# Keeping y in DRAM for the final sum, in place of rebuilding it from the split layer norm

**Trace summary.** How to read it: one execution, slowest core, us unless ns; L and a number is a source line. 1 busy time by engine, 2 the same in 40 slices (tenths; PEclk the granted TensorE clock), 3 DMA queues, 4 the chain that set the end, 5 groups by cost and what they waited for, 6 DMA issues and landing times.

```text
span 1031.2 us, 13614 instructions
## 1 busy us (share of the span) xinstructions
PE 947.8 (92%) x4938; PEld 444.2 (43%) x4938; DVE 651.1 (63%) x950; ACT 314.7 (31%) x316; POOL 176.3 (17%) x99
## 2 busy tenths in 40 slices
PE   0689999988879869979999999999999999999998
PEld 0244444433345336434444444444444444444443
DVE  7797676996998989598634434525344355353323
ACT  3556667776734334222110110101101101011000
POOL 0024334662334658000000000000000000000000
PEclk9999999999998969989999999999999999999999
DMA  8868766555521100212210111102101111020000
GB/s 308 304 246 304 287 226 217 190 184 183 183 82 42 41 0 2 83 51 92 82 62 31 61 42 50 66 26 71 61 31 61 38 54 61 31 71 20 31 21 31
DMA packets 32499, 103.80 MB, mean 101 GB/s; under 512 B 5584, under 2 KB 5584, under 8 KB 30288
## 3 DMA queue, kind: packets, MB, share of 16 engines
q1 hardware_dynamic: 32336, 103.32, 28.5%
q0 software_dynamic: 128, 0.02, 0.1%
HBM read 86.53 MB, written 16.79 MB: 100 GB/s over the span
## 4 chain that ended last, share of the span: by engine, by line
PE 73%; DVE 17%; issue 5%; ACT 2%; DVEq 1%; POOL 1%; DMA 1%; SPq 0%; ACTq 0%; POOLq 0%
PE ps L1335 19%; PE ps L1337 19%; PE ps L1336 19%; PE ps L1191 14%; DVE XY L828 4%; DVE XY L782 4%; DVE RX L823 2%; DVE bnst L716 1%; DVE XY L764 1%; DVE RX L792 1%; DVE R L980 1%; DVE wst L973 1%; PE ps L1222 1%; POOL acc L414 1%; DMA XY<-in_x 1%
## 5 line engine op out<-in xcount | busy, mean ns | idle before, releaser
L1335 PE MATMUL ps<-XY,R 128*128 128x512 f16 x1024 | 389.7, 381 | 9.4 <-DVE R L980 7.2
L1336 PE MATMUL ps<-XY,R 128*128 128x512 f16 x1024 | 389.6, 380 | 0.0
L1337 PE MATMUL ps<-XY,R 128*128 128x512 f16 x1024 | 389.6, 380 | 0.0
L1125 DVE TENSOR_TENSOR acc<-acc,RQ 128x512 f32<-128x512 f32 x63 | 43.4, 689 | 243.9 <-ACT acc L659 243.9
L659 ACT ACTIVATE acc<-ps,rsel,osc 128x512 f32<-128x512 f32 x63 | 48.6, 777 | 473.7 <-PE ps L1337 439.5
L1335 PEld LDWEIGHTS ps<-XY,R 128*128 128x128 f16 x1024 | 100.6, 98 | 129.5 <-issue 11.3
L1337 PEld LDWEIGHTS ps<-XY,R 128*128 128x128 f16 x1024 | 100.5, 98 | 121.8 <-issue 1.8
L1336 PEld LDWEIGHTS ps<-XY,R 128*128 128x128 f16 x1024 | 100.5, 98 | 119.0 <-issue 1.7
L1191 PE MATMUL ps<-R,RQ 128*128 128x512 f16 x512 | 114.7, 383 | 13.5 <-DVE XY L764 7.9
L372 POOL PARTITION_ALL_REDUCE wst<-wst x14 | 7.8, 556 | 498.0 <-DVE wst L973 469.4
L1191 PEld LDWEIGHTS ps<-R,RQ 128*128 128x128 f16 x512 | 49.6, 99 | 78.7 <-DVE XY L764 10.8
(11 more groups left out here) (157 smaller groups left out, 858.2 us busy)
## 6 DMA issues: line engine op xcount, KB each, us to landing
RC<-in_ctx_t SPq DMA_DIRECT2D x64, 512.0 KB, 4.4
XY<-in_x SPq DMA_DIRECT2D x16, 1024.0 KB, 7.6
XY<-in_xT SPq DMA_DIRECT2D x32, 512.0 KB, 5.7
out_t<-RQ SPq DMA_DIRECT2D x64, 256.0 KB, 2.0
RC<-in_w_t SPq DMA_DIRECT2D x8, 1024.0 KB, 4.9
R<-in_w_t SPq DMA_DIRECT2D x8, 1024.0 KB, 5.9
RX<-row_stats SPq DMA_DIRECT2D x1, 2048.0 KB, 7.0
RX<-in_cent_t SPq DMA_DIRECT2D x1, 512.0 KB, 4.5
```

Of the source, the lines that this page charges most:

```text
L1335: pe.matmul(acc, w_hi[s][:, k, :], hi, start=(k == 0), stop=False)
L1336: pe.matmul(acc, w_hi[s][:, k, :], lo, start=False, stop=False)
L1337: return pe.matmul(acc, w_lo[s][:, k, :], hi, start=False, stop=(k == NK - 1))
```

**Old kernel.**

| what | value |
|---|---|
| time, median of 3 runs | 1032.48 us (1030.99 to 1033.93) |
| the profiled execution: time, span | 1033.02 us, 1031.2 us |
| PE busy | 947.8 us (92%) |
| DVE busy | 651.1 us (63%) |
| ACT busy, POOL busy | 314.7 us (31%), 176.3 us (17%) |
| DMA, mean over the span | 101 GB/s, 103.80 MB |
| read and written in DRAM | 86.53 MB, 16.79 MB |

**Reference program.**

```python
def setup_inputs():        # shapes
    x: (2, 1024, 2048) f32;  ctx_4096: (2, 2048, 2048) f32
    weight: (2048, 2048);  bias: (2048,);  centroids: (64, 2048);  assignments: (2048,) int32

def fake_quant(x, scale, zp):
    return (clip(round(x / scale + zp), 0, 255) - zp) * scale

def reference(x, ctx_4096, ...):
    # attention: y = x + fq(layernorm(x)) @ fq(ctx)
    x = x + matmul(fake_quant(layernorm(x), x1_scale, x1_zp), fake_quant(ctx_4096, x2_scale, x2_zp))
    # second layer: n = layernorm(y), rows in one list of 2048
    n = layernorm(x).reshape(-1, 2048)
    dots = softmax(n @ centroids.T / 0.1, axis=-1)
    hits = dots > 0.01
    query_sel, cluster_sel = any(hits, axis=1), any(hits, axis=0)
    row_sel = cluster_sel[assignments]
    dense = n @ weight.T + bias
    return x + where(query_sel[:, None] & row_sel[None, :], dense, 0).reshape(x.shape)
```

**Modification.** Each tile of y is stored to DRAM (16 MiB in all, 512 KB a tile) by SyncE's queue as soon as both its groups have been added, and centring a tile waits until that tile is stored. In the dense layer SyncE loads each group of y (256 KB) into its output buffer as soon as the group before in that buffer has been stored, and VectorE adds the masked dense result to it. The three VectorE operations that rebuilt y for each group go, and with them the saving of mean and deviation by GpSimd and their load.

```diff
@@ -51,7 +51,7 @@
     assert B == 2 and NK * P == D and NT * P == D and OT == NT and MT == 8 and GB == 2
-    stats_dram = nc.dram_tensor("row_stats", (2, M), F32, kind="Internal").ap()
+    y_d = nc.dram_tensor("y_kept", (B, NT, P, MB), F32, kind="Internal").ap()
     with ExitStack() as ctx:
         def sb(name, shape, dt):
@@ -100,7 +100,6 @@
         q2_b = RX[:, 2 * D * 2:].bitcast(F16).rearrange("p (s k n) -> p s k n", s=2, k=NK)
         q2 = [q2_a[:, 0], q2_a[:, 1], q2_b[:, 0], q2_b[:, 1]]
         q1T1 = R0[:, :].bitcast(F16).rearrange("p (k m) -> p k m", k=NK)
-        mean_std = RX[:, :].bitcast(F32).rearrange("p (s m) -> p s m", s=2)
         XR = 4
@@ -151,7 +150,7 @@
-        rs = sb("rs", [P, 5, MT], F32)
+        rs = sb("rs", [P, 4, MT], F32)
@@ -165,21 +164,22 @@
...
+        kept, y_in = [kept0, kept1], [y_in0, y_in1]
...
@@ -267,6 +267,14 @@
                 apart(sp, n)
                 sp.dma_start(XY[:, n, b * MB:(b + 1) * MB], xT_v[n, :, b * MB:(b + 1) * MB]).then_inc(xt_in[s], 16)
+            def keep_y(b, n, s):
+
+                wait(sp, y_ready, group_no(b, n, GB - 1))
+                apart(sp, n)
+                wait(sp, kept[s], 8 * (b * NT + n - s))
+                apart(sp, n)
+                sp.dma_start(y_d[b, n], XY[:, n, b * MB:(b + 1) * MB]).then_inc(kept[s], 16)
+
             sp.dma_start(par[:, :], params).then_inc(par_in, 16)
             for j in range(PEEL):
                 load_x(2 * j, 0)
@@ -291,6 +299,8 @@
                 if not last:
                     for p in range(2):
                         load_xT(0, 2 * i + 2 + p, p)
+                for p in range(2):
+                    keep_y(0, 2 * i - 2 + p, p)
             load_x(MT + 2, 0)
             feed0(1, 1)
@@ -307,15 +317,23 @@
             wait(sp, attn_ready, NT * GB)
             load_xT(1, 0, 0)
+            for p in range(2):
+                keep_y(0, NT - 2 + p, p)
             def feed1(n, p):
                 load_xT(1, n + 1, 1 - p)
                 load_ctx(NT + n + 2)
-
-            with sp.Fori(0, NT // 2 - 1) as i:
+                if not (isinstance(n, int) and n < 2):
+                    keep_y(1, n - 2, p)
+
+            for p in range(2):
+                feed1(p, p)
+            with sp.Fori(1, NT // 2 - 1) as i:
                 for p in range(2):
                     feed1(2 * i + p, p)
             load_xT(1, NT - 1, 1)
+            for n in range(NT - 4, NT - 2):
+                keep_y(1, n, n % 2)
             for h in range(2):
                 wait(sp, cu8_ready[h], T_ALL)
@@ -323,23 +341,37 @@
             wait(sp, attn_ready, T_ALL * GB)
             sp.dma_start(w_f[1], w_t[1]).then_inc(w_in[1], 16)
+            for n in range(NT - 2, NT):
+                keep_y(1, n, n % 2)
             def load_w(o, s):
                 wait(sp, wlo_ready, o - 1)
                 sp.dma_start(w_f[s], w_t[o]).then_inc(w_in[s], 16)
-            def store(o):
+            def load_y(o, g):
+
+                n = GA * o + g
+                wait(sp, stored[g % 2], 8 * (n - g % 2))
+                apart(sp, o)
+                sp.dma_start(out_sb[g % 2], y_d[g // GB, o, :, (g % GB) * G:(g % GB + 1) * G]).then_inc(y_in[g % 2], 16)
+
+            def store(o, more=True):
                 for g in range(GA):
                     wait(sp, final_step, GA * o + g + 1)
+                    apart(sp, o)
                     sp.dma_start(out_t[o, :, g * G:(g + 1) * G], out_sb[g % 2]).then_inc(stored[g % 2], 16)
+                    if g + 2 < GA:
+                        load_y(o, g + 2)
+                    elif more:
+                        load_y(o + 1, g + 2 - GA)
             load_w(2, 0)
             load_w(3, 1)
-
-            wait(sp, lo_ready, T_ALL)
-            wait(sp, stats_saved, 16 * 2 * B)
-            sp.dma_start(mean_std, stats_dram.partition_broadcast(P)).then_inc(stats_in, 16)
+            for s in range(2):
+                wait(sp, kept[s], 16 * NT)
+            for g in range(2):
+                load_y(0, g)
             for o in range(2):
                 store(o)
             with sp.Fori(1, OT // 2 - 1) as j:
@@ -347,7 +379,7 @@
                     load_w(2 * j + s + 2, s)
                     store(2 * j + s)
             for o in range(OT - 2, OT):
-                store(o)
+                store(o, more=o < OT - 1)
             for s in range(2):
                 wait(sp, stored[s], 16 * OT * GA // 2)
@@ -371,18 +403,6 @@
                 apart(pool, o)
                 pool.partition_all_reduce(wst[:, s, 1:2], wst[:, s, 0:1], P, bass.bass_isa.ReduceOp.max).then_inc(wall_ready, 1)
-            def save_mean(b):
-
-                wait(pool, stats_saved, 32 * b)
-                pool.wait_ge(mu_ready, GB * (b + 1))
-                pool.dma_start(stats_dram[0:1, b * MB:(b + 1) * MB], MR[0:1, :]).then_inc(stats_saved, 16)
-
-            def save_std(b):
-                pool.wait_ge(stats_saved, 32 * b + 16)
-                pool.wait_ge(std_ready, b + 1)
-                pool.dma_start(stats_dram[1, b * MB:(b + 1) * MB].rearrange("(t p) -> p t", p=P), rs[:, 4, :],
-                               allow_slow_non_contiguous=True).then_inc(stats_saved, 16)
-
             def add_sum(b, n):
                 wait(pool, y_ready, group_no(b, n, GB - 1))
@@ -419,19 +439,15 @@
                         add_square(0, 4 * i + 2 * p + s, s, first=isinstance(i, int) and p + s == 0)
-            save_mean(0)
             squares0(0)
             with pool.Fori(1, NT // 4) as i:
                 squares0(i)
-            save_std(0)
             with pool.Fori(NT // 4, NT // 2) as i:
                 for p in range(2):
                     n = 2 * i + p
                     add_sum(1, n)
-            save_mean(1)
             for j in pool_tiles:
                 add_square(1, j, j % 2, first=(j == 0))
-            save_std(1)
             pool.wait_ge(consts, 7)
@@ -513,7 +529,6 @@
             def inverse_rows(b):
-                act.wait_ge(stats_saved, 32 * b + 16)
                 for g in range(GB):
                     wait(act, rb_ready, GB * b + g + 1)
                     act.activation(MR[:, g * G:(g + 1) * G], ps[4 + g][:, :], ACT.Copy).then_inc(rrow_ready, 1)
@@ -778,6 +793,8 @@
                     dve.tensor_tensor(accs[b], accs[b], yv, ALU.add).then_inc(acc_ready, 1)
             def centre(b, j, s):
+                wait(dve, kept[s], 8 * (b * NT + j - s) + 16)
+                apart(dve, j)
                 v = XY[:, j, b * MB:(b + 1) * MB]
                 dve.tensor_tensor(v, v, MR, ALU.subtract).then_inc(xc_ready, 1)
@@ -796,7 +813,6 @@
                 v, root, y, a = [rs[:, n, :] for n in range(4)]
                 base = 4 * b
                 dve.wait_ge(varp_ready, b + 1)
-                wait(dve, stats_saved, 32 * b)
                 dve.tensor_scalar(v, ps[4][:, 0:MT], EPS, None, ALU.add).then_inc(vt_ready, 1)
                 dve.wait_ge(vroot_ready, b + 1)
                 dve.reciprocal(y, root).then_inc(r_step, 1)
@@ -811,8 +827,6 @@
                 for t in range(MT):
                     last = dve.tensor_scalar(rdiag[:, t, :], ident[:, :], rs[:, 3, t:t + 1], None, ALU.mult)
                 last.then_inc(rdiag_ready, 1)
-
-                dve.tensor_tensor(rs[:, 4, :], v, a, ALU.mult).then_inc(std_ready, 1)
             def scale_rows(b, j, s, slots=2):
@@ -1099,31 +1113,20 @@
             out_scale(0, 0)
             query_diagonals(1)
-            dve.wait_ge(stats_in, 16)
-
-            def rebuild_y(o, g):
-
-
-                n, b, mg, u = GA * o + g, g // GB, g % GB, out_sb[g % 2]
-                hi, lo = [XYh[:, o, (2 * b + h) * MB + mg * G:(2 * b + h) * MB + (mg + 1) * G] for h in range(2)]
-                wait(dve, stored[g % 2], 16 * (GA // 2 * o + g // 2))
-                dve.tensor_tensor(u, hi, lo, ALU.add).then_inc(y_step, 1)
-                dve.wait_ge(y_step, 3 * n + 1)
-                dve.scalar_tensor_tensor(out=u, in0=u, scalar=1.0 / XN_SCALE, in1=mean_std[:, 1, g * G:(g + 1) * G],
-                                         op0=ALU.mult, op1=ALU.mult).then_inc(y_step, 1)
-                dve.wait_ge(y_step, 3 * n + 2)
-                dve.tensor_tensor(u, u, mean_std[:, 0, g * G:(g + 1) * G], ALU.add).then_inc(y_step, 1)
+            def y_there(o, g):
+
+                wait(dve, y_in[g % 2], 8 * (GA * o + g - g % 2) + 16)
+                apart(dve, o)
             def finish(o, s, groups=range(GA)):
                 for g in groups:
                     n, u, t = GA * o + g, out_sb[g % 2], t_out[g % 2]
-                    rebuild_y(o, g)
                     dve.wait_ge(masked_ready, n + 1)
                     if isinstance(o, int) and o == 0:
                         dve.wait_ge(qbc_ready, g + 1)
                     dve.tensor_tensor(t, t, q_bc[:, g * G:(g + 1) * G], ALU.mult).then_inc(select_step, 1)
-                    dve.wait_ge(y_step, 3 * n + 3)
+                    y_there(o, g)
```

(14 more changed lines are left out.)

**Outcome.** New time over old: 1.0064, so slower.

The changed kernel takes 1039.87 us (median of 6 runs, 1037.3 to 1041.4), against 1032.51 us for the kernel before (6 runs). The medians are 7.4 us apart. The ratio is 1.0064, with a 95% interval of 1.0048 to 1.008, so some 5 to 8 us: the kernel became slower. The profiled execution took 1039.04 us, with a span of 1037.2 us, 6.0 us more than before.

What follows compares the result with a forecast made beforehand. The prediction took TensorE to set the pace from about 450 us to the end, with little slack for context tiles in batch 0. Sum: 1032.5 + 3.0 - 1.3 = 1034.2 us, range 1030.5 to 1041.0 us.

Steps and rivals of the forecast that it cites:

- Nothing is gained in the dense layer but ahead of weight block 2: Dense layer: VectorE's 192 dropped operations pay only where a matmul waits for VectorE, at the stretch's start; loading y costs nothing.
- About 1.3 us gained ahead of weight block 2, limited by ScalarE's high half: Weight block 2's low half: could begin 2.05 us earlier without the rebuild, but ScalarE's high half leaves about 1.3 us.
- Batch 0 costs 3 us, since two of six pairs of tiles lose one store's 1.5 us: Attention, batch 0: stores landing ahead of context halves delay TensorE by 1.5 us in two of six pairs, 3 us.
- Nothing is lost in batch 1: Attention, batch 1: DMA share of 0.55 leaves room and VectorE is busiest, 64.6 of 75 us; no cost counted.
- The strongest way to end slower: Batch 0: the DMA queue becomes the bound, every pair loses one store's 1.5 us, 9 us in all; time 1040.2 us.
- The outcome held to be likeliest: Whole kernel: time changes by no more than 0.3%, chance 0.50; slower by over 0.3% had 0.41, faster 0.09.

**Why the prediction found the direction and undersized the cost.**

**The main cause.** The kernel is 7.4 us slower (1039.87 against 1032.51 us) because, in batch 0 of the attention, SyncE puts two stores of y, 512 KB each, into its DMA queue just ahead of the next context loads. Those loads land later and the quantising of the context falls behind TensorE. At the end of batch 0 TensorE waits 1.8 us for a context tile, and at the start of batch 1 it waits 4.3 us for rows that ScalarE places only after the last late tile; it was idle for 0.5 us there before. The 16 matmuls behind that gap, in part at a granted clock of 0.50 (1.2 GHz, the lower level), take another 1.7 us. Without the stores of batch 0 the kernel took 1031.12 us; with the stores alone added to the kernel before it took 1039.63 us; with the same number of stores of 8 partitions in place of 128 it took 1032.16 us; with the full stores, one behind each context tile rather than two together, 1034.68 us.

**Why bytes in the queue become time.** A half of a context tile has one buffer: its next load is issued only when the half has been quantised. So the load, the quantising (1.25 us on ScalarE) and the issue make a ring. The chain of waits shows what leads. From 84 to 137 us of the kernel before it is TensorE:
```profile
by line: PE ps L1191 97.7%; PE ps L1174 2.5%
...
97.54 13.81 PE ps L1191 x64
111.35 0.45 PE ps L1174 x8
```
From 70 to 180 us of the changed kernel it is the context's ring (start, us, what):
```profile
by line: DMA RC<-in_ctx_t 57.3%; PE ps L1193 20.5%; ACT cu L502 10.2%; ACT R L487 3.6%; issue 3.4%; PE ps L1215 1.6%; ACT RQ L495 1.1%; SPq L259 0.8%; DVE cu L771 0.7%; PE ps L1176 0.4%; ACTq L230 0.3%; PE ps L1209 0.2%; DVEq L779 0.1%; DVE
...
90.72 7.38 DMA RC<-in_ctx_t
...
98.20 1.25 ACT cu L502
...
106.50 7.05 DMA RC<-in_ctx_t
...
121.50 7.60 DMA RC<-in_ctx_t
...
137.65 7.93 DMA RC<-in_ctx_t
...
152.85 7.90 DMA RC<-in_ctx_t
```
TensorE needs 14.26 us for a pair of tiles (13.81 + 0.45). The loads behind the two stores take 7.1 to 7.9 us, and a turn of the ring 15.5 us ((152.85 - 90.72) / 4): 1.3 us a pair too slow. At first tiles already quantised cover that: the tile that TensorE begins at 89.99 us had been ready for 3.7 us, the one at 140.12 us for 0.4 us, and the next is 1.8 us late. So TensorE is not idle up to 145 us; from 145 to 175 us it is idle for 5.6 us more than before, and 1.7 us go to the lower clock. With one store behind each context tile the context comes at 13.8 us a pair, in time for TensorE. VectorE's additions of the product carry the 7.4 us through batch 1, from its first (172.28 us before, 179.72 us after) to its last (305.86 and 313.27 us).

The Trainium skill, in "DMA: Bandwidth & Descriptors", section "Queues, rings and completion order", says that on each DMA engine the descriptors of a ring (there the list of transfers of one queue, not the ring of load and use above) are consumed in ring order. The runs agree with it: the same bytes in another order gave 5.2 us back.

**Point by point.**
- *Nothing is gained in the dense layer but ahead of weight block 2.* Right. VectorE has 129 us less to do; it waits 14.3 us for the loads of y (5 waits), and TensorE waits for nothing behind weight block 2, before or after.
- *About 1.3 us gained ahead of weight block 2, limited by ScalarE's high half.* The step came as forecast: the low half begins 1.3 us sooner after the first group's work, waits for ScalarE, and TensorE's wait falls from 7.2 to 6.1 us. It is there in every trace: from the first reading of weight block 2 by VectorE to the low half it is 11.5 to 11.8 us in the four kernels that load y and 12.8 to 12.9 us in the two that rebuild it. How much of it reaches the end is open: the kernel without the stores of batch 0 was faster than before, by a ratio of 0.9976 (0.996 to 0.9993), but the changed kernel (1039.87 us) was no faster than the kernel before with the stores alone added (1039.63 us).
- *Batch 0 costs 3 us, since two of six pairs of tiles lose one store's 1.5 us.* This step was undersized: it cost 7.4 us. The cause and the place were right, the wait for context tiles in batch 0, but the term was a guess on the mean DMA share (some 0.93 forecast, 0.87 measured), which leaves room on paper. The share says nothing on the order: what had to be priced was the ring's turn against TensorE's 14.26 us a pair, and the two stores in a row lengthen every turn. The step also left out that matmuls behind the gap run at a lower granted clock, 1.7 of the 7.4 us, and that ScalarE, once late, holds up the first rows of batch 1 as well.
- *Nothing is lost in batch 1.* Right: the changed kernel is 7.44 us behind the kernel before at batch 1's first addition of the product and 7.41 us at its last, with the stores moved there too, at a DMA share of 0.73.
- *The strongest way to end slower: each pair loses one store's 1.5 us, 1040.2 us.* The number is near what came (1039.87 us), in part by luck. The context did fall behind by 1.3 us in every pair, near the 1.5 us assumed, but TensorE lost nothing in the first pairs; most of its loss came at once at the change of batches, in the wait for batch 1's rows and at the lower clock. And what set the 1.3 us was the queue's order rather than its rate.

The sum was 1034.2 us; with 7.4 us in the place of 3.0 us it would have been 1038.6 us. The outcome held to be likeliest, a change within 0.3% (chance 0.50), did not come; the slower one (0.41) did. That the time lies in the range of 1030.5 to 1041.0 us owes more to the range's width, which took in the slow case of 1040.2 us, than to the sum.

**What stays open.** Moving the stores to a queue of their own was not tried, and why one store behind each context tile delays the loads less in sum than two behind every second was not followed load by load. The intervals between the last addition of batch 1 and the first reading of weight block 2 vary between the kernels by up to 1.9 us (121.6 to 123.5 us), and from the low half of block 2 to the end by 1.1 us; no part of the change has been found that goes with that, and the 6.0 us between the two profiled spans holds such parts (7.4 from batch 0, less 0.9 up to weight block 2, less 1.2 of gain at its low half, and 0.6 more behind it).

**What to carry to other kernels.**

A store put into the queue that feeds a single-buffered stream is priced on that stream's ring (load, use, next issue) against the engine that it feeds, and not on the mean share of the DMA engines: at a share of 0.87 the order of the queue was worth 5 us. Where such stores must be issued in a busy stretch, their order is worth a trial: here one behind each context tile cost 5.2 us less than two together. Work taken from an engine that runs beside the leading one (129 us of VectorE here) pays only at the places where the leading engine waits for it.

**What the runs showed of the hardware that was not expected.**

With stores and loads mixed, the DMA engines moved up to 420 GB/s over 5 us (155 to 160 us of the changed kernel), where the prediction had taken some 353 GB/s as the most from the window's mean; and the kernel with the stores spread moved 339 GB/s over 90 us, more than the 312 GB/s of the same bytes in the other order. The granted clock of TensorE was 0.50, the lower of its two levels (1.2 GHz), from 169 to 172 us, behind a gap of 4.3 us in which TensorE did nothing; the 16 matmuls there took 1.7 us longer, which made this gap dearer than its own length. Behind a gap of 1.6 us, with the stores spread, the clock stayed at 1.00.
